# Moving the first rope product into its PSUM bank, in an attention and gated-FFN kernel

### What does this kernel compute?

```python
q = (x @ wq).reshape(B, S, N_Q_HEADS, HEAD_DIM)
k = (x @ wk).reshape(B, S, N_KV_HEADS, HEAD_DIM)
...
def _rope(t, pos):
    t1, t2 = (t[..., :half], t[..., half:])
    return jnp.concatenate([t1 * cos - t2 * sin, t1 * sin + t2 * cos], axis=-1)
```

### What does the change do?

The product writes its result over the projection in the PSUM bank instead of into `rot_a`. The addition reads the product from the bank and is the first to write `rot_a`; the wait for the earlier user of `rot_a` moves from the product to the addition. TensorE, before it fills a bank again, waits for the addition instead of the product.

```diff
@@ project
                         if before == V:
                             wait(pe, s_vcopy, block)
                         else:
-                            wait(pe, s_rot_a, QK * block)
+                            wait(pe, s_rot, QK * block)
                     else:
-                        wait(pe, s_rot_a, QK * block + c - 1)
+                        wait(pe, s_rot, QK * block + c - 1)
@@ TensorE, end of the last iteration
-                        wait(pe, s_rot_a, QK * 2 * ITERS)
+                        wait(pe, s_rot, QK * 2 * ITERS)
@@ rotate_a
                 dve.wait_ge(s_swap, 2 * (r + 1))
-                wait(dve, s_qklo, r - 1)
-                dve.tensor_tensor(rot_a[:, slot, :], bank_chunk[c % 2][:, :], cos_sin[:, 0, par * BLK:(par + 1) * BLK],
+                dve.tensor_tensor(bank_chunk[c % 2][:, :], bank_chunk[c % 2][:, :], cos_sin[:, 0, par * BLK:(par + 1) * BLK],
                                   ALU.mult).then_inc(s_rot_a, 1)
@@ rotate
                 dve.wait_ge(s_rot_b, r + 1)
                 dve.wait_ge(s_rot_a, r + 1)
-                dve.tensor_tensor(rot_a[:, slot, :], rot_a[:, slot, :], rot_b[:, slot, :], ALU.add).then_inc(s_rot, 1)
+                wait(dve, s_qklo, r - 1)
+                dve.tensor_tensor(rot_a[:, slot, :], bank_chunk[c % 2][:, :], rot_b[:, slot, :], ALU.add).then_inc(s_rot, 1)
```

### What does the profiler show before the change?

How to read it: one execution, slowest core, us unless ns; L and a number is a source line. 1 busy time by engine, 2 the same in 40 slices (tenths; PEclk the granted TensorE clock), 3 DMA queues, 4 the chain that set the end, 5 groups by cost and what they waited for, 6 DMA issues and landing times. The chain is left out here.

```text
span 1613.9 us, 24626 instructions
## 1 busy us (share of the span) xinstructions
PE 1515.0 (94%) x7770; PEld 1205.7 (75%) x7770; DVE 1226.2 (76%) x2052; ACT 1015.1 (63%) x2590; POOL 892.7 (55%) x698
## 2 busy tenths in 40 slices
PE   5999999999999999999999999999999999869997
PEld 4778787877777778878787878777878878655553
DVE  6777777787777778777777777777778777776886
ACT  4666667666666666666667666666666666554443
POOL 4555655465555555555655465555555555243775
PEclk9999999999999999999999999999999999989998
DMA  6001010111010010103010111010010101530332
GB/s 208 20 21 49 27 50 27 37 34 43 27 50 27 27 43 21 56 20 102 27 49 27 37 33 44 27 49 27 21 49 21 56 21 37 192 110 30 101 106 95
DMA packets 82383, 82.64 MB, mean 51 GB/s; under 512 B 5009, under 2 KB 58257, under 8 KB 82129
## 3 DMA queue, kind: packets, MB, share of 16 engines
q1 hardware_dynamic: 82256, 81.09, 15.7%
HBM read 70.58 MB, written 10.49 MB: 50 GB/s over the span
## 5 line engine op out<-in xcount | busy, mean ns | idle before, releaser
L1027 POOL TENSOR_TENSOR prob<-prob,rinv 128x512 f32<-128x512 f32 x128 | 133.5, 1043 | 324.1 <-DVE rinv L792 324.1
L440 PE MATMUL bank<-xn_hi,w_hi 128*128 128x512 f32 x768 | 305.9, 398 | 3.9 <-DVE rot_a L760 2.4
L440 PE MATMUL bank<-xn_lo,w_hi 128*128 128x512 f32 x768 | 301.2, 392 | 0.0
L440 PE MATMUL bank<-xn_hi,w_lo 128*128 128x512 f32 x768 | 300.8, 392 | 0.0
L1018 POOL TENSOR_TENSOR q_lo<-rot_a,q_hi 128x512 fp32r<-128x512 f32 x128 | 173.9, 1359 | 189.8 <-ACT q_hi L589 189.8
L1005 POOL TENSOR_TENSOR rot_b<-rot_b,cos_sin 128x512 f32<-128x512 f32 x160 | 213.5, 1335 | 5.6 <-ACT rot_b L575 5.6
L542 PE MATMUL bank<-wo_hi,o_hi 128*128 128x512 f32 x512 | 211.4, 413 | 1.4 <-DVE o_lo L886 1.4
L767 DVE TENSOR_TENSOR rot_a<-rot_a,rot_b 128x512 f32<-128x512 f32 x160 | 198.8, 1242 | 16.9 <-POOL rot_b L1005 15.9
L589 ACT ACTIVATE q_hi<-rot_a 128x512 fp32r<-128x512 f32 x128 | 80.5, 629 | 204.1 <-DVE rot_a L767 204.1
L668 ACT ACTIVATE pt_hi<-pt 128x512 fp32r<-128x512 f32 x128 | 81.0, 633 | 194.8 <-DVE pt L907 190.2
L542 PE MATMUL bank<-wo_hi,o_lo 128*128 128x512 f32 x512 | 201.2, 393 | 0.0
(11 more groups left out here) (124 smaller groups left out, 3414.8 us busy)
## 6 DMA issues: line engine op xcount, KB each, us to landing
raw<-in_L_attn_wq_dram SPq DMA_DIRECT2D x64, 256.0 KB, 2.8
raw<-in_L_attn_wo_dram SPq DMA_DIRECT2D x64, 256.0 KB, 3.8
raw<-in_L_attn_wk_dram SPq DMA_DIRECT2D x16, 256.0 KB, 2.9
raw<-in_L_attn_wv_dram SPq DMA_DIRECT2D x16, 256.0 KB, 2.8
xt<-in_L_attn_x_dram SPq DMA_DIRECT2D x16, 256.0 KB, 4.5
attention_scratch<-acc SPq DMA_DIRECT2D x16, 256.0 KB, 2.7
x_in<-in_L_attn_x_dram SPq DMA_DIRECT2D x16, 256.0 KB, 2.8
att_in<-attention_scratch SPq DMA_DIRECT2D x16, 256.0 KB, 3.1
```

The costliest lines, as they stand in the source:

```text
L440: last = pe.matmul(bank[:, :], w[:, c, k, :], rhs, start=(k == 0 and i == 0), stop=(k == KT - 1 and i == 2))
L1027: pool.tensor_tensor(cur, cur, over_keys(rinv[:, j % 2, :]), ALU.mult).then_inc(s_prob, 1)
```

### How fast was the old version?

| quantity | before |
|---|---|
| median of 3 runs | 1617.71 us (1616.09 to 1620.32) |
| profiled execution, own time | 1615.99 us |
| its span in the trace | 1613.9 us |
| TensorE matmul busy | 1515.0 us (94%) |
| VectorE busy | 1226.2 us (76%) |
| ScalarE busy | 1015.1 us (63%) |
| GpSimd busy | 892.7 us (55%) |

### What was expected?

The prediction took TensorE to bound the kernel in the attention loop. It summed 43 us of stalls, less 40 us coming back, plus 5 us in the first block: about 8 us slower, 1626 us, range 1610 to 1644 us.

### Faster or slower?

Run time went down by 0.84%.

The changed kernel takes 1602.64 us (median of 4 runs, 1601.01 to 1607.34), against 1617.81 us before (4 runs). The ratio is 0.9916, with a 95% interval of 0.9899 to 0.9933: 15 us faster.

The account below looks back on a forecast made before the run.

Parts of the forecast that it names:

- the addition itself: Rotation addition on VectorE: about 690 ns instead of 1242, so 160 additions free some 88 us of VectorE.
- The price of the later release: TensorE waits for the addition, not the product: about 43 us over 16 heads, plus 5 us in the first block.
- a stall of 2.7 us: Second tile of each key-value head: TensorE waits for an addition behind two low parts, about 43 us over 16 heads.
- The first block: Before the loop, already waiting 2.4 us on the bank: chunks run one by one, 5 us more.
- The tile after the stall: Next tile of each head: TensorE running late hides waits that follow, an estimated 1.5 us.
- the size of the gain: Attention loop: hidden waits and faster additions together bring back 40 us; the two recorded waits allow at most 47 us.
- the second half: Second half of each head: the faster additions take another 1 us off.
- the prediction's sum: Per head, 1.5 us in the tile after the stall and 1 us in the second half, together 40 us.
- the cap of 47: TensorE's loop waits, 28.3 us for low parts and 18.8 for the last query head: at most 47 us removable.
- The strongest counter-case: Stall hides all that follows in its head, additions remove nearly all 47 us: 7 us gained, near 1611 us.

### Why the time fell where it was forecast to rise

**The main cause.** The addition now reads one operand from PSUM, takes 682 ns instead of 1242, and this is worth more than the later release of the bank costs. Moving the release alone, with the product left in SBUF, made the kernel 51 us slower (1667.44 us); the full change is 15 us faster than before (1602.64 us), so the operand in PSUM is worth about 65 us. The prediction had the addition itself right: it forecast 690 ns and 88 us of VectorE freed, and 682 ns and 89 us were measured. What it had wrong is what that time is worth to TensorE.

**How the addition became shorter.** Two timelines show the same addition of a head's fifth tile, VectorE and GpSimd, both times released by GpSimd and both times with the next GpSimd instruction, which makes the low part of a weight, already at work. Before:

```profile
715.73 1.29 POOL L1022 TENSOR_TENSOR w_lo<-raw,w_hi 128x512 fp32r<-128x512 f32 x1
...
715.81 1.76 DVE L767 TENSOR_TENSOR rot_a<-rot_a,rot_b 128x512 f32<-128x512 f32 x1 [1.07 <-POOL rot_b L1005]
```

After:

```profile
714.73 1.30 POOL L1022 TENSOR_TENSOR w_lo<-raw,w_hi 128x512 fp32r<-128x512 f32 x1
...
714.80 0.69 DVE L767 TENSOR_TENSOR rot_a<-bank,rot_b 128x512 f32<-128x512 f32 x1 [1.07 <-POOL rot_b L1005]
```

With two SBUF operands the addition begins 0.08 us behind the GpSimd instruction and ends 0.55 us after it; with one of the two in PSUM it runs at full speed beside it. Over the trace of before, the 64 additions that met no GpSimd instruction took 0.68 or 0.69 us. Of the 96 that overlapped one, 95 took 1.07 to 1.78 us; the other, at 0.68 us, had begun ahead of the GpSimd instruction. After, all 160 took 0.674 to 0.693 us, though 81 of them overlapped one.

The other VectorE instructions of the trace of before that read two 128x512 fp32 tensors bear this out. The product, with one operand in PSUM, took at most 0.70 us, though 144 of 160 overlapped GpSimd. The low part of the probabilities, with both in SBUF, took 0.68 or 0.69 us in the 145 cases without GpSimd and up to 1.78 us in the 63 with it.

The Trainium skill, page "SBUF — State Buffer", section "Who interferes with whom", says that a VectorE instruction with two SBUF inputs contends with a GpSimd instruction that reads SBUF, and that one with at most one SBUF input outside the two-port modes does not. The 1.76 and the 0.69 us agree with it.

**The price of the later release: foreseen.** A head here is one iteration of the attention loop, with 8 tiles; a stretch is the time from the first output-projection matmul of one tile to that of the next, as a mean over heads 2 to 15. In the second tile TensorE has to wait for an addition that stands behind two low parts on VectorE, and a stall of 2.7 us was forecast there in every head. TensorE waited 2.65 us, and where the clock stayed up the stretch with the stall, into tile 2, grew by 2.42 us (10.64 to 13.06). The first block was forecast to lose 5 us and lost 5.84 (64.78 to 70.62). The tile after the stall was forecast to win back 1.5 us, since a late TensorE finds its waits already over; with the release alone moved it won back 1.27 (12.84 to 11.57).

**A price that was not foreseen: the clock.** In 9 of the 16 heads of the trace after, the matmuls behind the stall ran at half speed for a while, which took 1.5 us more (14.55 us against 13.06), some 13 us in all. With the release alone moved it was 13 heads, and some 9 of the 65 us lie in that stretch.

**The step that failed: the size of the gain.** The prediction gave the shorter additions 1 us a head, in the second half, and capped everything that could come back at the 47 us of recorded waits (28.3 us for the low parts, 18.8 us for the last query head). Measured, the second half gave 2.27 us a head: 0.56, 0.66 and 1.05 us in the stretches into tiles 5, 6 and 7. The stretch into tile 3 gave 2.06 us; of this the later release alone wins back 1.27, so the shorter additions brought 0.79 more there, which the prediction left out. Together that is 4.33 us a head where the prediction's sum had 2.5. With 1.5 us in the last head, which has few projections left, that is some 67 us over 16 heads instead of 40, and above the cap of 47 as well.

The cap was wrong because the wait list counts idle time from the modelled end of the last matmul, and not from when the next one was due. The timeline of TensorE before, in a head's third tile:

```profile
774.03 0.47 PE L517 MATMUL bank<-pt_hi,v_hi 128*128 128x512 f32 x1 [0.87 <-DVE pt_lo L916]
774.34 0.40 PE L517 MATMUL bank<-pt_hi,v_lo 128*128 128x512 f32 x1
774.57 0.40 PE L517 MATMUL bank<-pt_lo,v_hi 128*128 128x512 f32 x1
775.08 0.50 PE L517 MATMUL bank<-pt_hi,v_hi 128*128 128x512 f32 x1
775.42 0.39 PE L517 MATMUL bank<-pt_hi,v_lo 128*128 128x512 f32 x1
```

Matmuls of this size start 0.23 us apart when nothing holds them (774.34 to 774.57), but a row lasts 0.39 us or more. The matmul at 775.08 came 0.51 us after its forerunner, so 0.28 us late, and its row shows no wait at all; the next followed after 0.34 us, 0.11 us late again. Only spacings show such losses. Take the median spacing of each shape as its free one, and add up by how much each start came later. In the trace before that is 6.6 to 6.7 us in most heads, and after, in the heads in which the clock stayed up, 4.8 us. This fall of 1.8 us fits the time of a head, which went from 86.5 to 84.6 us there. TensorE's idle time by its rows was 2.9 us a head and became 2.6 to 2.7, as if next to nothing had been won.

**The sum as measured.** In the trace a head costs 3.16 us more in the stretch with the stall, the clock included, and 4.33 us less in those behind it, 1.2 us less in all. Over the first 15 heads that is 17 us off; the last head costs 2.4 us more, the start 5.8 us and the part behind the last head 0.5 us. That leaves the 8.4 us by which the span fell. The median of the runs fell by 15 us. The three runs whose trace is not read here had a mean granted clock of 0.98 to 0.983 against 0.977 in the one that is, which fits fewer stalls followed by the low clock, but that is not shown.

**The strongest counter-case** in the prediction, stalls that hide what follows and additions that remove nearly all recorded waits, ending near 1611 us, named the right direction. Its 7 us do not follow from the prediction's own terms: 43 us of stall and 5 us at the start, less the whole cap of 47, leave 1 us slower. It would have taken some 55 us coming back; 67 came.

**Half of the stall was avoidable.** Moving the addition of the second tile ahead of the two low parts on VectorE cut the stall to 1.25 us and the time to 1570.15 us, with no wait coming back in the other tiles. So half of the stall had come from the order of VectorE's instructions, and not from the later release as such.

### What carries over to other kernels?

Where VectorE and GpSimd work side by side, look at the spread of an instruction's durations and not at its mean: one that takes 0.68 us alone and 1.76 us beside GpSimd has its remedy in where an operand lies. Putting one operand of a two-tensor operation into PSUM is such a remedy, but the bank is then held until that operation; check on each engine's order of work what stands ahead of it. And a list of waits is a lower bound of what they cost on a pipelined engine: price a gain by the spacing of starts, or by the time from one tile to the next, before capping it.

### What did the runs show of the hardware that was not expected?

**A stall of 2.65 us sometimes brings the clock down.** Busy time by window of the kernel after, around the stall in two heads that follow each other (TensorE busy, weight loads, VectorE, ScalarE, GpSimd, granted clock, share and rate of the DMA):

```profile
753.00:758.00 5.00, 5.00 (x25) 4.10 (x25) 4.10 (x7) 3.77 (x8) 5.00 (x4) 1.00 0.33 98
758.00:763.50 5.50, 2.85 (x13) 2.04 (x12) 4.70 (x9) 4.35 (x13) 1.91 (x2) 1.00 0.02 6
...
838.00:842.50 4.50, 4.50 (x23) 3.71 (x22) 3.98 (x6) 3.34 (x7) 4.50 (x4) 1.00 0.35 102
842.50:848.00 5.50, 2.87 (x10) 2.03 (x9) 4.77 (x9) 4.27 (x13) 1.90 (x2) 0.83 0.06 16
```

Both heads do the same work and wait equally long, 2.65 and 2.63 us. In the first the clock stays at 1.00 (2.4 GHz); in the second it falls, and the matmuls behind the stall start further apart:

```profile
846.29 0.80 PE L440 MATMUL bank<-xn_hi,w_hi 128*128 128x512 f32 x1 [2.63 <-DVE rot_a L767]
846.88 0.63 PE L440 MATMUL bank<-xn_lo,w_hi 128*128 128x512 f32 x1
847.31 0.63 PE L440 MATMUL bank<-xn_hi,w_lo 128*128 128x512 f32 x1
847.74 0.63 PE L440 MATMUL bank<-xn_hi,w_hi 128*128 128x512 f32 x1
```

They start 0.43 us apart where 0.23 is usual, and the granted clock from 846.3 to 849.4 us is 0.50, the lower level of 1.2 GHz. From the second head on the two cases alternate in this trace, 13.06 and 14.56 us. With the release alone moved, 13 of 16 heads took the longer time, 14.4 us or more, and the granted clock fell to 0.50 around the end of the stall in each of them. With the stall cut to 1.25 us none did: the stretch took 11.65 to 11.70 us in all 16 heads. What decides between the two at 2.65 us was not tried.

**A one-operand multiplication meets GpSimd too.** Multiplying one SBUF tile by 1, in the place of the addition, took 0.41 us at best, but 1.50 us where a GpSimd instruction had begun just ahead of it. The timelines of VectorE and GpSimd, of the kernel with that multiplication:

```profile
700.19 1.30 POOL L1022 TENSOR_TENSOR w_lo<-raw,w_hi 128x512 fp32r<-128x512 f32 x1
...
700.27 1.50 DVE L767 TENSOR_SCALAR rot_a<-rot_a 128x512 f32<-128x512 f32 x1 [1.06 <-POOL rot_b L1005]
```

So fewer SBUF operands alone are no way out: this operation is quicker when alone and still stands behind GpSimd. The same section of the Trainium skill ("SBUF — State Buffer", "Who interferes with whom") lists `tensor_scalar` among the operations that may run in a two-port mode and then contend; the 1.50 us agrees.
